# A gated recurrence with a feed-forward block: VectorE's work on other steps, h by one activation, kept_lo on VectorE in every step

## The chip, the cores and the metric

One Trainium2 chip, one of its cores. The metric is the device time of one execution in microseconds, lower is better. The engines are TensorE (PE; PEld is its weight load), VectorE (DVE), ScalarE (ACT), GpSimd (POOL) and SyncE (SP, which only issues DMAs here).

## The reference

Sixteen sequences of 256 positions with 256 features go through a recurrence with a gate, and then through a quantised feed-forward block, each with a residual:

```python
xn = layernorm(x)
for t in range(256):                      # over the sequence; 16 rows at a time
    r = decay * r + ctx[:, t] * ctx[:, t]
    inp = (xn[:, t] * r) @ Wi.T + bi
    gate = sigmoid(inp @ Wg.T + bg)
    blended = gate * state + (1 - gate) * inp
    state = tanh(blended @ A.T + inp @ Bm.T)
    attn[:, t] = state @ Wo.T + bo
x = x + attn
y = act_quant(layernorm(x))               # 127 steps of the row's largest absolute value
h = silu(y @ q(Wgate).T) * (y @ q(Wup).T) # 1024 wide
out = x + act_quant(h) @ q(Wdown).T
```

q() rounds weights to -1, 0 or 1 times their mean absolute value.

## The kernel before, in words

A tile is 8 positions of all 16 sequences, 128 rows; there are 32. Only the state's product with A has to go position by position. The loop `phase` therefore runs one tile's recurrence (`now`) in 8 steps s = 0 to 7, and between the steps does the work of neighbouring tiles: the input norm of the tile three ahead (`norm_tile`) and the scan over r, the transposes and r products of the tile two ahead (`next_tile`), the input and gate products of the tile one ahead (`front_tile`), and for the tiles behind the residual, the second norm and the quantisation (`back_tile`), the 1024-wide h (`h_tile`), and the down product and output (`last_tile`). Phases run from -3 to 34; 0 to 31 hold a recurrence. Each engine has its own program, written out by hand in this order and kept in step by semaphores, so an instruction that waits holds up all that stands behind it on its engine.

One step of the recurrence: `state` (ACT, L392) of the step before is multiplied with the step's `scaled_gate` twice, once into float16, `kept_hi` (DVE, L514), and once into float32, `kept` (L249). `kept_lo` (L253) is what the rounding lost, kept minus kept_hi. TensorE multiplies A, held as three bfloat16 parts, with kept_hi (12 small products) and then with kept_lo (8 more, both L725) into `z_bank`, and ScalarE takes tanh of that: the next state. kept and kept_lo are both made by `kept_parts` on GpSimd in seven steps, and on VectorE in step `KEPT_ON_VECTOR` = 3. In that step GpSimd makes `rstd2`, the second norm's factor (`reciprocal_root`, L317 and L319).

Behind each step's products stand TensorE's other products: with wi (L709, step 0), wg (L709, step 2), bm_sb (L716, step 3), a_sb times cand (L716, step 5), wo_sb (L792, step 1), the inner products into `g_bank` and `u_bank` (L730, steps 6, 7, 0, 1), transposes (L818, L826, L847) and the down products (L744).

VectorE's other work, by step, with the functions that the change touches: in step 7 the input norm `xn` (L695) and the first quarter of h; in steps 0 to 3 the rest of h. h is made in three passes. ScalarE writes the sigmoid of a half of `g_bank` (`sigmoid`, L378), VectorE multiplies it with g and its scale (`silu_part`, L527), and then quarter by quarter with `u_bank` (`up_quarter`, L537), and takes the largest absolute value (`max_part`, L546). In step 2 come `x2` and its statistics (L577 to L586), in step 3 `y`, in step 4 a row of very small operations up to `y_round` (L600 to L629), in step 5 `cand`, the statistics of the next input (L645, L656), the scan's first column (L654) and `ret`, in step 6 `gu_step`, `d_step`, the scan `r_run` (L679) and the output `x_out` (L689).

```python
            def kept_parts(eng, ops, tile, s):
                ops.tensor_tensor(kept[:, :, :], state_before(eng, tile, s), ...
                after(eng, kept_done[s], tile)
                after(eng, hi_done[s], tile)
                ops.tensor_tensor(kept_lo[:, :, :], kept[:, :, :], kept_hi[:, :, :], ALU.subtract)
```

Of the kernel before, what the change touches and what calls it, by code (L numbers as in the profile page):

```python
# [8 lines left out]
ALU = mybir.AluOpType  # L41
# [3 lines left out]
P = 128  # L45
# [13 lines left out]
SILU_PARTS = ((0,), (1,), (2, 3))  # L59
# [8 lines left out]
KEPT_ON_VECTOR = 3  # L68
# [15 lines left out]
def gated_recurrence_ffn(nc, x, ctx_t, wi, bi, wg, bg, a, bm, wo, bo, decay, w_gate, w_up, w_down, out):  # L84
    with ExitStack() as stack:
# [17 lines left out]
        bi_sb, bg_sb, decay_sb = (sb(n, [P, KB]) for n in ("bi_sb", "bg_sb", "decay_sb"))  # L103
# [80 lines left out]
        a_scaled, a_part_done, a_rest_done = sem("a_scaled"), sem("a_part_done"), sem("a_rest_done")  # L184
        w_summed, w_totalled, w_joined, w_meaned, w_scaled, w_rounded, w_clamped, w_ready = (
# [16 lines left out]
        g_done, u_done, sig_done = (sems(n, 2) for n in ("g_done", "u_done", "sig_done"))  # L202
        silu_done = sems("silu_done", len(SILU_PARTS))
# [7 lines left out]
        def active(tile):  # L211
            base, off = tile
            return not isinstance(base, int) or 0 <= base + off < TILES

        def after(eng, semaphore, tile, back_by=0):


            base, off = tile
            count = base + (off + 1 - back_by)
            if isinstance(count, int):  # L220
                count = min(count, TILES)
            if not isinstance(count, int) or count > 0:
                eng.wait_ge(semaphore, count)  # L223

        def after_dma(eng, pair_of_sems, tile, back_by=0):

            base, off = tile
            off -= back_by
            count = base * 8 + ((off - off % 2) * 8 + 16)
            if not isinstance(count, int) or count > 0:  # L230
                eng.wait_ge(pair_of_sems[off % 2], count)
# [26 lines left out]
        def _(sp):  # L258
            def load_front(tile):
                base, off = tile  # L260
                b = off % 2

                after(sp, xn_done, tile, 2)
                sp.dma_start(x_in[b][:, :], x[base + off, :, :]).then_inc(x_loaded[b], 16)
                after(sp, squared, tile, 2)
                sp.dma_start(ctx_in[b][:, :, :, :].rearrange("p k b t -> p (k b t)"),
                             ctx_t[base + off, :, :]).then_inc(ctx_loaded[b], 16)

            def phase(base, off):
# [29 lines left out]
        def _(pool):  # L299
# [21 lines left out]
            def phase(base, off):  # L321
                b = off % 2
# [575 lines left out]
```

## Time and profile before

| what | value |
|---|---|
| runs | 461.7, 462.5, 465.43 us; median 462.5 |
| the profiled execution | 463.7 us, its span 461.8 us |
| PE busy | 410.9 us, 89% of the span |
| DVE busy | 383.6 us, 83% |
| ACT busy | 232.0 us, 50% |
| POOL busy | 227.3 us, 49% |

The span goes from the first to the last instruction of the program, and 1.9 us of the execution lie outside it. The rows below are from the profiled execution, so that what is worked out from them stands beside 463.7 us. A timeline's row begins with its start in the span and its duration, both in us; "xN" merges neighbours of one kind. A busy PE is modelled, and does not say that PE is at its peak.

### The profile page before, as it was taken

What the parts mean: (1) busy time and instruction counts of PE and PEld (TensorE: products, weight loads), DVE (VectorE), ACT (ScalarE), POOL (GpSimd) and SP (SyncE); (2) the same over time, 40 slices, a digit from 0 to 9 for tenths busy, and PEclk for the clock granted to TensorE, in tenths of its full rate; (3) what the DMA queues carried; (4) which work ended last, traced back from release to release, by engine and by line L of the source; (5) the groups of instructions that cost most, each with busy time, mean ns of one, the idle gap of its engine ahead of it and who ended that gap; (6) DMA issues with size and microseconds to landing.
All of it is one profiled execution on the core that took longest, in us unless ns stands there. A gap on an engine that the chain in (4) does not pass through costs nothing. (4 is left out here: it accounts for less than half of the span.)

```text
span 461.8 us, 18602 instructions
## 1 busy us (share of the span) xinstructions
PE 410.9 (89%) x7112; PEld 365.2 (79%) x7174; DVE 383.6 (83%) x1408; ACT 232.0 (50%) x628; POOL 227.3 (49%) x650
## 2 busy tenths in 40 slices
PE   1789899999999999999999999999999999999843
PEld 0777778888888888888889888888888888888622
DVE  4675988898998888898899888889898888887663
ACT  2555455555455455555555545555545545555431
POOL 2244555555455545555544555555554554544310
PEclk9957999999999999999999999999999999999776
DMA  7801101111011111111011111111001111000000
GB/s 213 322 2 37 35 4 47 49 46 28 26 47 49 48 49 48 47 50 41 22 36 49 49 48 48 47 49 47 27 26 48 49 48 49 26 25 26 13 11 23
DMA packets 20248, 22.56 MB, mean 49 GB/s; under 512 B 2624, under 2 KB 19136, under 8 KB 19776
## 3 DMA queue, kind: packets, MB, share of 16 engines
q1 hardware_dynamic: 19584, 20.33, 14.2%
q8 instruction: 56, 0.92, 0.9%
q10 hardware_dynamic: 576, 1.05, 0.7%
q14 instruction: 32, 0.26, 0.2%
HBM read 17.17 MB, written 4.19 MB: 46 GB/s over the span
## 5 line engine op out<-in xcount | busy, mean ns | idle before, releaser
L392 ACT ACTIVATE state<-z_bank 128x32 f32<-128x32 f32 x256 | 50.6, 198 | 191.1 <-PE z_bank L725 187.2
L725 PEld LDWEIGHTS z_bank<-kept_hi,a_part 128*128 128x128 bf16 x3072 | 110.3, 96 | 26.3 <-DVE kept_hi L514 13.6
L725 PE MATMUL z_bank<-kept_hi,a_part 128*128 128x16 f16 x3072 | 115.5, 170 | 7.7 <-DVE kept_hi L514 6.1
L249 POOL TENSOR_TENSOR kept<-state,scaled_gate 128x32 f32<-128x32 f32 x224 | 59.2, 264 | 110.6 <-ACT state L392 110.1
L725 PE MATMUL z_bank<-kept_lo,a_part 128*128 128x16 f16 x2048 | 89.9, 170 | 16.1 <-POOL kept_lo L253 16.0
L253 POOL TENSOR_TENSOR kept_lo<-kept,kept_hi 128x32 f16<-128x32 f32 x224 | 75.2, 336 | 42.7 <-DVE kept_hi L514 32.6
L725 PEld LDWEIGHTS z_bank<-kept_lo,a_part 128*128 128x128 bf16 x2048 | 69.3, 96 | 19.8 <-POOL kept_lo L253 18.9
L527 DVE SCALAR_TENSOR_TENSOR h<-g_bank,gu_step,sig 128x256 f32<-128x256 f32 (+1 forms) x96 | 54.5, 568 | 15.7 <-ACT sig L378 15.7
L514 DVE TENSOR_TENSOR kept_hi<-state,scaled_gate 128x32 f16<-128x32 f32 x256 | 48.0, 187 | 22.9 <-ACT state L392 21.8
L537 DVE TENSOR_TENSOR h<-h,u_bank 128x256 f32<-128x256 f32 x128 | 53.2, 417 | 11.6 <-PE u_bank L730 11.3
L378 ACT ACTIVATE sig<-g_bank,gu_step 128x512 f32<-128x512 f32 x64 | 44.0, 688 | 10.2 <-PE g_bank L730 10.2
L546 DVE TENSOR_REDUCE h_max<-h 128x1 f32<-128x256 f32 (+1 forms) x96 | 48.4, 504 | 0.4 <-issue 0.3
L744 PE MATMUL down_bank<-w_q,hq_t 128*128 128x256 bf16 x256 | 44.3, 281 | 1.1 <-ACT hq_t L453 1.1
L317 POOL TENSOR_TENSOR var<-mv,eps 128x1 f32<-128x1 f32 x64 | 13.6, 212 | 57.4 <-DVE mv L586 44.0
L431 ACT ACTIVATE h_round<-h,h_scale 128x1024 f32<-128x1024 f32 x32 | 36.6, 1143 | 10.0 <-DVE h_scale L623 9.9
L709 PE MATMUL front<-ret,wi_sb 128*128 128x128 f32 x256 | 38.0, 294 | 1.6 <-DVE ret L663 1.5
L319 POOL TENSOR_TENSOR rstd<-var,minus_half 128x1 f32<-128x1 f32 x64 | 36.8, 575 | 5.0
L709 PE MATMUL front<-inp,wg_sb 128*128 128x128 f32 x256 | 37.9, 293 | 0.9 <-ACT inp L408 0.9
L716 PE MATMUL z_bank<-inp,bm_sb 128*128 128x128 f32 x256 | 38.0, 294 | 0.0
L716 PE MATMUL z_bank<-cand,a_sb 128*128 128x128 f32 x256 | 36.4, 286 | 0.0
L730 PE MATMUL g_bank<-w_q,yq_t 128*128 128x512 bf16 x96 | 32.1, 389 | 3.5 <-ACT yq_t L438 1.2
L709 PEld LDWEIGHTS front<-ret,wi_sb 128*128 128x128 f32 x256 | 32.6, 199 | 2.1 <-issue 2.1
(79 smaller groups left out, 749.7 us busy)
## 6 DMA issues: line engine op xcount, KB each, us to landing
x_in<-x SPq DMA_DIRECT2D x32, 128.0 KB, 2.2
ctx_in<-ctx_t SPq DMA_DIRECT2D x32, 128.0 KB, 2.5
x_res<-x SPq DMA_DIRECT2D x32, 128.0 KB, 2.4
out<-x_out SPq DMA_DIRECT2D x32, 128.0 KB, 1.7
w_f<-w_gate SPq DMA_DIRECT2D x1, 1024.0 KB, 5.1
w_f<-w_up SPq DMA_DIRECT2D x1, 1024.0 KB, 7.1
w_f<-w_down SPq DMA_DIRECT2D x1, 1024.0 KB, 9.2
wg_sb<-wg ACTq DMA_DIRECT2D x1, 256.0 KB, 3.6
```

What stands on the lines that cost most here:

```text
L249: ops.tensor_tensor(kept[:, :, :], state_before(eng, tile, s), scaled_gate[tile[1] % 2][:, :, s, :], ALU.mult).then_inc(kept_done[s], 1)
L253: ops.tensor_tensor(kept_lo[:, :, :], kept[:, :, :], kept_hi[:, :, :], ALU.subtract).then_inc(lo_done[s], 1)
L378: nc.scalar.activation(sig[:, n * HALF:(n + 1) * HALF], g_bank[n][:, :], ACT.Sigmoid, scale=step[:, 0:1]).then_inc(sig_done[n], 1)
L392: nc.scalar.activation(state[b][:, :, s, :], z[b][:, :, s, :], ACT.Tanh).then_inc(state_done[s], 1)
L514: nc.vector.tensor_tensor(kept_hi[:, :, :], state_before(dve, tile, s), scaled_gate[tile[1] % 2][:, :, s, :], ALU.mult).then_inc(hi_done[s ...
L527: nc.vector.scalar_tensor_tensor(h[:, at:to], g_bank[half][:, at - half * HALF:to - half * HALF], step[:, 0:1], sig[:, at:to], ALU.mult, A ...
L537: nc.vector.tensor_tensor(part, part, u_bank[n][:, at:at + QUARTER], ALU.mult).then_inc(up_done[q], 1)
L546: nc.vector.tensor_reduce(h_max[:, n:n + 1], h[:, at:to], AX.X, ALU.max, apply_absolute_value=True).then_inc(h_max_done[n], 1)
L709: last = nc.tensor.matmul(out_ps[:, n, :], weights[:, k, n * P:(n + 1) * P], moving[:, k, :], start=(k == 0), stop=(k == KB - 1))
L716: last = nc.tensor.matmul(z_bank[b][:, n * P:(n + 1) * P], weights[:, k, n * P:(n + 1) * P], moving[:, k, :], start=(start and k == 0), st ...
L725: last = nc.tensor.matmul(z[tile[1] % 2][:, n, s, :], a_part[part][:, k, n * P:(n + 1) * P], kept_part[:, k, :], start=False, stop=True, s ...
L744: last = nc.tensor.matmul(down_ps, hq_t[:, j, :], wdown_q[:, j, :], start=(j == 0), stop=(j == JB - 1))
```

## The change

- `KEPT_ON_VECTOR` becomes (3, 6): VectorE makes `kept` in steps 3 and 6, and GpSimd in the other six. `kept_lo` is made by VectorE in all eight steps, straight behind `kept_hi`, with a wait for `kept`.
- `sigmoid` and `silu_part` go. ScalarE writes Silu of each half of `g_bank` into `h` at once (`silu`), in the places where it wrote the sigmoid. `sig` is gone.
- The gate is written as `gate_tanh` = tanh of half its argument; sigmoid(v) is (tanh(v/2) + 1) / 2, so `scaled_gate` takes half of KEPT_UNIT as scale and bias, and `cand` is multiplied with `a_half`, A times one half. `a_half` and `bg_half` are made once.
- The statistics of the next input move from step 5 to the end of step 7 (`norm_statistics`), its factor on GpSimd from step 6 to step 0 of the next phase, and `xn` from step 7 to step 1 of the next phase (`normalise`), behind the third quarter of h. `x_out` moves from step 6 to step 7.
- Tiles are plain numbers in place of pairs (base, off); that changes no instruction. TensorE's order stays as it was.

```diff
-KEPT_ON_VECTOR = 3
+KEPT_ON_VECTOR = (3, 6)
...
-        def kept_parts(eng, ops, tile, s):
+        def kept_product(eng, ops, tile, s):
             ops.tensor_tensor(kept[:, :, :], state_before(eng, tile, s), scaled_gate[tile % 2][:, :, s, :],
                               ALU.mult).then_inc(kept_done[s], 1)
-            after(eng, kept_done[s], tile)
-            after(eng, hi_done[s], tile)
-            ops.tensor_tensor(kept_lo[:, :, :], kept[:, :, :], kept_hi[:, :, :], ALU.subtract).then_inc(lo_done[s], 1)
...
 # GpSimd
-                    if active(now) and s != KEPT_ON_VECTOR:
+                    if active(now) and s not in KEPT_ON_VECTOR:
...
-                        kept_parts(pool, nc.gpsimd, now, s)
+                        kept_product(pool, nc.gpsimd, now, s)
...
-                    if s == 6 and active(norm_tile):
-                        reciprocal_root(rstd1, var1, mv1, mv1_done, var1_done, rstd1_done, xn_done, norm_tile)
+                    if s == 0 and active(next_tile):
+                        reciprocal_root(rstd1, var1, mv1, mv1_done, var1_done, rstd1_done, xn_done, next_tile)
...
 # ScalarE
-            def sigmoid(tile, n, step):
+            def silu(tile, n, step):
                 after(act, g_done[n], tile)
                 after(act, gu_step_done, tile)
-                after(act, silu_done[n + 1], tile, 1)
-                nc.scalar.activation(sig[:, n * HALF:(n + 1) * HALF], g_bank[n][:, :], ACT.Sigmoid,
-                                     scale=step[:, 0:1]).then_inc(sig_done[n], 1)
+                after(act, h_round_done, tile, 1)
+                nc.scalar.activation(h[:, n * HALF:(n + 1) * HALF], g_bank[n][:, :], ACT.Silu,
+                                     scale=step[:, 0:1]).then_inc(silu_done[n], 1)
...
 # VectorE
-                if s == KEPT_ON_VECTOR:
-                    kept_parts(dve, nc.vector, tile, s)
+                if s in KEPT_ON_VECTOR:
+                    kept_product(dve, nc.vector, tile, s)
+                after(dve, kept_done[s], tile)
+                after(dve, hi_done[s], tile)
+                nc.vector.tensor_tensor(kept_lo[:, :, :], kept[:, :, :], kept_hi[:, :, :],
+                                        ALU.subtract).then_inc(lo_done[s], 1)
...
                     if s == 0 and active(h_tile):
                         up_quarter(h_tile, 0)
-                        silu_part(h_tile, 1, gu_step[b])
                         max_part(h_tile, 0)
                         up_quarter(h_tile, 1)
                     if s == 1 and active(h_tile):
                         max_part(h_tile, 1)
-                        silu_part(h_tile, 2, gu_step[b])
                         up_quarter(h_tile, 2)
+                    if s == 1 and active(next_tile):
+                        normalise(next_tile)
...
-                    if s == 6 and active(last_tile):
+                    if s == 7 and active(last_tile):
...
-                    if s == 7 and active(norm_tile):
-                        after(dve, rstd1_done, norm_tile)
...
-                    if s == 7 and active(back_tile):
-                        silu_part(back_tile, 0, gu_step[1 - b])
+                    if s == 7 and active(norm_tile) and p != FIRST_PHASE:
+                        norm_statistics(norm_tile)
```

VectorE before, from step 5 through step 7 of a phase (kept_hi stands at the head of each step; state_doneN is the tanh of step N):

```order
L514 TENSOR_TENSOR kept_hi<-state,scaled_gate 128x32 [waits state_done4]
L637 SCALAR_TENSOR_TENSOR cand<-gate,inp 128x256 [waits ac_done,inp_done,gate_done]
L645 BN_STATS stats<-x_in 128x6 [waits x_loaded0]
L654 COPY scan_in<-r_run 128x32 [waits stats1_done,xn_done,scanned]
L656 BN_AGGR mv<-stats 128x2
L663 TENSOR_TENSOR ret<-front,r_run 128x256 [waits wi_done,scanned,xn_t_done]
L514 TENSOR_TENSOR kept_hi<-state,scaled_gate 128x32 [waits state_done5]
L668 TENSOR_SCALAR gu_step<-w_mean,y_step 128x2
L672 TENSOR_SCALAR d_step<-h_clip,w_mean 128x1
L679 SCALAR_TENSOR_TENSOR r_run<-decay_mask,scan_in 128x288 [waits ret_done,carried,squared]
L689 SCALAR_TENSOR_TENSOR x_out<-down_bank,d_step,x_out 128x256 [waits x2_copied,d_step_done,down_done]
L514 TENSOR_TENSOR kept_hi<-state,scaled_gate 128x32 [waits state_done6]
```

and now, from the kept_hi of step 6:

```order
L475 TENSOR_TENSOR kept_hi<-state,scaled_gate 128x32 [waits state_done5]
L209 TENSOR_TENSOR kept<-state,scaled_gate 128x32 [waits state_done5]
L481 TENSOR_TENSOR kept_lo<-kept,kept_hi 128x32 [waits hi_done6,kept_done6]
L628 TENSOR_SCALAR gu_step<-w_mean,y_step 128x2
L632 TENSOR_SCALAR d_step<-h_clip,w_mean 128x1
L639 SCALAR_TENSOR_TENSOR r_run<-decay_mask,scan_in 128x288 [waits ret_done,carried,squared]
L475 TENSOR_TENSOR kept_hi<-state,scaled_gate 128x32 [waits state_done6]
L481 TENSOR_TENSOR kept_lo<-kept,kept_hi 128x32 [waits hi_done7,kept_done7]
L649 SCALAR_TENSOR_TENSOR x_out<-down_bank,d_step,x_out 128x256 [waits x2_copied,d_step_done,down_done]
L504 BN_STATS stats<-x_in 128x6 [waits x_loaded1]
L508 BN_AGGR mv<-stats 128x2 [waits stats1_done,xn_done]
```

The scan now stands behind its step's kept_lo, which stood on GpSimd; x_out and the input statistics stand in step 7, and step 5 has lost the statistics.

VectorE before, from step 1 to the head of step 3:

```order
L514 TENSOR_TENSOR kept_hi<-state,scaled_gate 128x32 [waits state_done0]
L546 TENSOR_REDUCE h_max<-h 128x1 [waits h_top_done,up_done1]
L527 SCALAR_TENSOR_TENSOR h<-g_bank,gu_step,sig 128x512 [waits sig_done1]
L537 TENSOR_TENSOR h<-h,u_bank 128x256 [waits silu_done2,u_done1]
L514 TENSOR_TENSOR kept_hi<-state,scaled_gate 128x32 [waits state_done1]
L537 TENSOR_TENSOR h<-h,u_bank 128x256 [waits silu_done2,u_done1]
L577 TENSOR_TENSOR x<-z_bank,x_res 128x256 [waits x2_copied,bo_added,wo_done]
L581 BN_STATS stats<-x 128x6 [waits x2_done]
L585 COPY stats_seen<-stats 128x1 [waits stats2_done]
L586 BN_AGGR mv<-stats 128x2
L514 TENSOR_TENSOR kept_hi<-state,scaled_gate 128x32 [waits state_done2]
```

and now:

```order
L475 TENSOR_TENSOR kept_hi<-state,scaled_gate 128x32 [waits state_done0]
L481 TENSOR_TENSOR kept_lo<-kept,kept_hi 128x32 [waits hi_done1,kept_done1]
L499 TENSOR_REDUCE h_max<-h 128x1 [waits h_top_done,up_done1]
L490 TENSOR_TENSOR h<-h,u_bank 128x256 [waits silu_done1,u_done1]
L514 TENSOR_SCALAR xn<-x_in,mv,rstd 128x256 [waits xn_t_done,rstd1_done]
L475 TENSOR_TENSOR kept_hi<-state,scaled_gate 128x32 [waits state_done1]
L481 TENSOR_TENSOR kept_lo<-kept,kept_hi 128x32 [waits hi_done2,kept_done2]
L490 TENSOR_TENSOR h<-h,u_bank 128x256 [waits silu_done1,u_done1]
L544 TENSOR_TENSOR x<-z_bank,x_res 128x256 [waits x2_copied,bo_added,wo_done]
L548 BN_STATS stats<-x 128x6 [waits x2_done]
```

xn now stands between the third quarter of h, which waits for u_done1, and the kept_hi of step 2; a kept_lo stands behind each kept_hi, and the pass with sig is gone.

GpSimd before, from step 6 to the head of the next phase:

```order
L249 TENSOR_TENSOR kept<-state,scaled_gate 128x32 [waits state_done5]
L253 TENSOR_TENSOR kept_lo<-kept,kept_hi 128x32 [waits hi_done6,kept_done6]
L317 TENSOR_TENSOR var<-mv,eps 128x1 [waits xn_done,mv1_done]
L319 TENSOR_TENSOR rstd<-var,minus_half 128x1 [waits var1_done]
L249 TENSOR_TENSOR kept<-state,scaled_gate 128x32 [waits state_done6]
L253 TENSOR_TENSOR kept_lo<-kept,kept_hi 128x32 [waits hi_done7,kept_done7]
L345 TENSOR_TENSOR x_res<-x_res,bo_sb 128x256 [waits res_loaded0]
```

and now, from step 5 to step 1:

```order
L209 TENSOR_TENSOR kept<-state,scaled_gate 128x32 [waits state_done4]
L209 TENSOR_TENSOR kept<-state,scaled_gate 128x32 [waits state_done6]
L301 TENSOR_TENSOR x_res<-x_res,bo_sb 128x256 [waits res_loaded0]
L209 TENSOR_TENSOR kept<-state,scaled_gate 128x32 [waits state_done7,scaled_gate_done]
L273 TENSOR_TENSOR var<-mv,eps 128x1 [waits xn_done,mv1_done]
L275 TENSOR_TENSOR rstd<-var,minus_half 128x1 [waits var1_done]
L209 TENSOR_TENSOR kept<-state,scaled_gate 128x32 [waits state_done0]
```

Each kept stands alone, step 6 has none, and the factor of the input norm stands behind the kept of step 0. ScalarE's list differs only in the functions and in the few instructions that are made once; there is one table load in either program, at the head.

## Rows read from the trace of the kernel before

**Rows 1.** Windows (us; busy PE, PEld, DVE, ACT, POOL; PEclk; DMA) of phases 17, 29.

```profile
245.09:257.95 12.86, 12.24 (x224) 11.06 (x226) 11.51 (x44) 6.78 (x20) 6.95 (x20) 1.00 0.20 61
398.88:411.08 12.20, 12.08 (x223) 11.00 (x224) 10.08 (x39) 6.47 (x18) 5.74 (x19) 1.00 0.10 27
```

**Rows 2.** Windows of L392 alone: phases 0 and 1, then 2 to 28.

```profile
20.31:50.65 30.34, 2.97 (x15) 0.72 0.10 28
50.65:398.88 348.23, 42.73 (x216) 1.00 0.14 42
```

**Rows 3.** Timeline of a step 6 and of ScalarE in step 7.

```profile
240.92 0.45 PE L725 MATMUL z_bank<-kept_hi,a_part 128*128 128x16 f16 x12
240.99 0.81 POOL L253 TENSOR_TENSOR kept_lo<-kept,kept_hi 128x32 f16<-128x32 f32 x1 [0.42 <-DVE kept_hi L514]
241.01 0.76 DVE L679 TENSOR_TENSOR_SCAN r_run<-decay_mask,scan_in 128x288 f32<-128x288 f32 x1
241.86 0.36 PE L725 MATMUL z_bank<-kept_lo,a_part 128*128 128x16 f16 x8 [0.50 <-POOL kept_lo L253]
...
242.71 0.69 ACT L378 ACTIVATE sig<-g_bank,gu_step 128x512 f32<-128x512 f32 x1 [0.25 <-PE g_bank L730]
...
243.64 0.20 ACT L392 ACTIVATE state<-z_bank 128x32 f32<-128x32 f32 x1 [0.24 <-PE z_bank L725]
```

**Rows 4.** Timeline of VectorE in steps 2 to 4, with one kept on POOL.

```profile
247.00 0.42 DVE L537 TENSOR_TENSOR h<-h,u_bank 128x256 f32<-128x256 f32 x1 [0.32 <-PE u_bank L730]
247.34 0.18 DVE L514 TENSOR_TENSOR kept_hi<-state,scaled_gate 128x32 f16<-128x32 f32 x1
...
247.86 0.42 DVE L577 TENSOR_TENSOR x<-z_bank,x_res 128x256 f32<-128x256 f32 x1
...
248.94 0.16 DVE L514 TENSOR_TENSOR kept_hi<-state,scaled_gate 128x32 f16<-128x32 f32 x1
249.02 0.18 DVE L249 TENSOR_TENSOR kept<-state,scaled_gate 128x32 f32<-128x32 f32 x1
...
249.24 0.19 DVE L253 TENSOR_TENSOR kept_lo<-kept,kept_hi 128x32 f16<-128x32 f32 x1
...
249.35 0.69 DVE L546 TENSOR_REDUCE h_max<-h 128x1 f32<-128x512 f32 x1
...
249.96 0.41 DVE L593 TENSOR_SCALAR y<-x,mv,rstd 128x256 f32<-128x256 f32 x1
...
250.29 0.18 DVE L514 TENSOR_TENSOR kept_hi<-state,scaled_gate 128x32 f16<-128x32 f32 x1
250.32 0.27 POOL L249 TENSOR_TENSOR kept<-state,scaled_gate 128x32 f32<-128x32 f32 x1 [0.40 <-ACT state L392]
250.39 0.15 DVE L600 TENSOR_REDUCE h_top<-h_max 128x1 f32<-128x3 f32 x1
...
251.36 0.39 DVE L629 TENSOR_SCALAR y_round<-y,y_scale 128x256 f32<-128x256 f32 x1
```

**Rows 5.** Timeline of TensorE: the first products of steps 2 to 5.

```profile
247.77 0.45 PE L725 MATMUL z_bank<-kept_hi,a_part 128*128 128x16 f16 x12
...
249.36 0.45 PE L725 MATMUL z_bank<-kept_hi,a_part 128*128 128x16 f16 x12
...
250.84 0.45 PE L725 MATMUL z_bank<-kept_hi,a_part 128*128 128x16 f16 x12
...
252.22 0.45 PE L725 MATMUL z_bank<-kept_hi,a_part 128*128 128x16 f16 x12
```

**Rows 6.** Timeline of the head, and of step 7 in phase 0.

```profile
9.24 0.43 DVE L645 BATCH_NORM_STATS2 stats<-x_in 128x6 f32<-128x256 f32 x1 [0.79 <-DMA x_in<-x]
...
33.73 0.54 POOL L249 TENSOR_TENSOR kept<-state,scaled_gate 128x32 f32<-128x32 f32 x1
```

**Rows 7.** Groups by line and form: busy us, mean ns, idle before.

```profile
L527 DVE SCALAR_TENSOR_TENSOR h<-g_bank,gu_step,sig 128x256 f32<-128x256 f32 x64 | 30.8, 481 | 15.7 <-ACT sig L378 15.7
L527 DVE SCALAR_TENSOR_TENSOR h<-g_bank,gu_step,sig 128x512 f32<-128x512 f32 x32 | 23.8, 742 | 0.0
```

More of the change, by code:

```diff
@@ L211, in active @@
         def active(tile):
-            base, off = tile
-            return not isinstance(base, int) or 0 <= base + off < TILES
+            return 0 <= tile < TILES
         def after(eng, semaphore, tile, back_by=0):
[L218 to L222, printed above, removed]
+            count = min(tile + 1 - back_by, TILES)
+            if count > 0:
                 eng.wait_ge(semaphore, count)
         def after_dma(eng, pair_of_sems, tile, back_by=0):
[L227 to L231, printed above, removed]
+            tile -= back_by
+            if tile >= 0:
+                eng.wait_ge(pair_of_sems[tile % 2], 16 * (tile // 2 + 1))
         def phases(phase):
             for p in range(FIRST_PHASE, END_PHASE):
-                phase(0, p)
+                phase(p)
         def state_before(eng, tile, s):
-            b = tile[1] % 2
+            b = tile % 2
             if s == 0:
@@ L534, in up_quarter @@
                 after(dve, u_done[n], tile)
-                after(dve, silu_done[min(q, len(SILU_PARTS) - 1)], tile)
+                after(dve, silu_done[n], tile)
                 part = h[:, q * QUARTER:(q + 1) * QUARTER]
@@ L547, in max_part, with norm_statistics, normalise, phase @@
                                         apply_absolute_value=True).then_inc(h_max_done[n], 1)
-            def phase(base, off):
-                b = off % 2
-                now, front_tile, next_tile, norm_tile = (base, off), (base, off + 1), (base, off + 2), (base, off + 3)
-                back_tile, h_tile, last_tile = (base, off - 1), (base, off - 2), (base, off - 3)
+            def norm_statistics(tile):
+                after_dma(dve, x_loaded, tile)
+                nc.vector.bn_stats(stats1[:, :], x_in[tile % 2][:, :]).then_inc(stats1_done, 1)
+                after(dve, xn_done, tile, 1)
+                after(dve, stats1_done, tile)
+                nc.vector.bn_aggr(mv1[:, :], stats1[:, :]).then_inc(mv1_done, 1)
+            def normalise(tile):
+                after(dve, rstd1_done, tile)
+                after(dve, xn_t_done, tile, 1)
+                nc.vector.tensor_scalar(xn[:, :], x_in[tile % 2][:, :], mv1[:, 0:1], rstd1[:, :], ALU.subtract,
+                                        ALU.mult).then_inc(xn_done, 1)
+            def phase(p):
+                b = p % 2
+                now, front_tile, next_tile, norm_tile = p, p + 1, p + 2, p + 3
+                back_tile, h_tile, last_tile = p - 1, p - 2, p - 3
                 for s in range(STEPS):
@@ L724, in step_products @@
                         for k in range(KB):
-                            last = nc.tensor.matmul(z[tile[1] % 2][:, n, s, :], a_part[part][:, k, n * P:(n + 1) * P],
+                            last = nc.tensor.matmul(z[tile % 2][:, n, s, :], a_part[part][:, k, n * P:(n + 1) * P],
                                                     kept_part[:, k, :], start=False, stop=True, skip_group_check=True)
@@ L785, in phase @@
                     if s == 1 and active(back_tile):
[L786 removed]
+                        if p == 1:
                             pe.wait_ge(attn_w[4], 16)
```

159 lines of the change are left out of this document (71 added, 88 removed).

## The prediction

> **What bounds the kernel now.** Begin with the windows [rows 1]. A phase takes 12.86 us, and TensorE is busy for 12.24 of them; VectorE has 11.51, ScalarE and GpSimd about half. So the recurrence does not wait for itself: behind each step's products TensorE's queue holds enough other products to cover the tanh and the next kept_hi. Phase 29, the first without a norm_tile, has the same products and takes 12.20 us, with TensorE busy 12.08. There lies a gap of 0.66 us a phase, and the timeline of step 6 shows where [rows 3]. TensorE starts on kept_hi at 240.92. Without a wait the 12 products hand over to those with kept_lo after 0.30 us; here these begin at 241.86, 0.64 late, 0.06 behind the end of a kept_lo that took GpSimd 0.81 us. The scan on VectorE started 0.02 later than that kept_lo and ended 0.03 before it: GpSimd stood until VectorE had finished reading. In phase 29 there is no scan, and the 0.64 is missing from the time. The other seven steps are set by TensorE's own queue, with VectorE close behind.
>
> That the scan and kept_lo exclude each other is what the Trainium skill says too (SBUF — State Buffer, "SBUF: two separate sides": VectorE with two SBUF inputs and GpSimd take one pair of ports by an exclusive lock). The same rule also speaks against the change, see the second rival.
>
> **The change, part by part**, for one phase, with times of [rows 4, 5], where steps 2 to 5 begin at TensorE at 247.77, 249.36, 250.84 and 252.22.
>
> Step 6: kept and kept_lo move to VectorE and stand ahead of the scan. In step 3 they stand so already: kept_lo starts 0.30 behind the start of its kept_hi and takes 0.19, together 0.49, where TensorE needs it 0.30 behind its own start, itself at least 0.24 behind the start of kept_hi. On time, if kept_hi is; the stall of 0.64 goes. What is late next is VectorE: it pays for kept_lo in seven more steps. A kept_lo holds VectorE's queue from the end of kept_hi (or of GpSimd's kept, if that is later) plus 0.04 until 0.11 later, when the next instruction starts. GpSimd's kept ends some 0.34 behind a state's end, so with kept_hi at once behind the state, some 0.3 us of the queue go; with kept_hi late, some 0.22. Removed are the three passes with sig, less 0.08 of overlap each: 0.40, 0.40 and 0.66, 1.46 us [rows 7]. Seven kept_lo cost 1.7 to 2.2. So VectorE's sum does not fall, and the order decides.
>
> Step 2 is the place. The third quarter of h starts at 247.00 because it waits for u_bank, whose product TensorE makes behind step 1. That stays. Now xn stands behind it: the quarter passes on after 0.34 (247.00 to 247.34), a pass of xn's kind after 0.33 (249.96 to 250.29). kept_hi starts at 247.67, ends at 247.85, and TensorE follows 0.06 later, at 247.91, where it was ready at 247.77: **0.14 late**.
>
> Step 3: kept_lo at 247.89, the fourth quarter at 248.00, x2 at 248.34 (0.34 on), the next kept_hi 1.08 behind x2 as in the rows (247.86 to 248.94), thus at 249.42. It ends at 249.58, TensorE starts at 249.64. Its own queue, 0.14 late, would be ready at 249.50: **0.14 more**.
>
> Step 4: kept_lo at 249.72 (0.30), the long maximum at 249.83, y at 250.44 (0.61), kept_hi at 250.77 (0.33), done at 250.95. TensorE is ready at 250.84 + 0.28 = 251.12. Not late.
>
> Step 5: kept_lo at 250.99, h_top at 251.10, y_round at 252.07 (0.97), kept_hi at 252.38 (0.39 less 0.08), done 252.57, TensorE at 252.63, ready at 252.22 + 0.28 = 252.50: **0.13 late**.
>
> Behind that VectorE recovers, since the input statistics are gone from step 5 and x_out from step 6, while steps 7, 0 and 1 have room where the sig passes stood and waited. The sum is 0.41 us a phase. I put a phase at 12.20 + 0.41 = 12.61, against 12.86 now: 0.25 less. Both ends of this: nothing late, 0.66 less; twice as late, 0.16 more.
>
> Phases 2 to 28 are 27, 348.23 us now [rows 2], 12.90 each, since a few contain hiccups, which I leave in: 27 x 0.25 = **-6.8**. Phase 29 has no scan to free and still has an xn: +0.4; the two after it together +0.1: **+0.5**.
>
> Phases 0 and 1 take 30.34 us [rows 2], at a mean granted clock of 0.72, so for part of it TensorE runs at the lower of its two levels, 1.2 GHz. VectorE rounds and clamps the weights there, passes of 128x1024, and GpSimd stands behind them as behind the scan: kept took 0.54 instead of 0.27, beginning late [rows 6]. With kept_lo on VectorE, no such pass starts before kept is ready. Four or five steps gain 0.4 to 1.3 us each and one or two lose 0.2: I take **-2.0**, an estimate from these rows, between -3.5 and +1.
>
> The head: ret of tile 0 no longer stands behind the statistics of tile 1, for which VectorE waited 0.79 us for a DMA [rows 6]; but the splitting of A, with one more pass for a_half, then bounds. I take **-0.7**, between -1.5 and +0.5.
>
> The tail: behind the last state there is no recurrence to fill, and h of the last two tiles is made on the chain. The two sig passes behind the first quarter, 0.48 and 0.74, with 0.1 of waiting and less the overlap, go from each: 1.1 us, twice, **-2.2**; at least half of it, since h waits for Silu in any case.
>
> The other edits cost nothing in time: tanh for sigmoid in the gate, half scales (same passes); x_in lands 2 us after its issue and is read a phase later; the factor of the input norm on GpSimd in step 0, 0.8 us, ends before step 1's kept.
>
> Sum: -6.8 + 0.5 - 2.0 - 0.7 - 2.2 = -11.2, from 463.7 to 452.5. The profiled execution is 1.2 above the median of the runs, so the forecast is **451.3 us**.
>
> **The rivals.** First, VectorE keeps up: if the passes overlap more than my spacings say, or the hiccups of some phases were locks too and go, up to 0.3 a phase more is gained: 27 x 0.3 = 8, so 443 to 448. For it: VectorE's windows leave 1.35 us idle. Against: three of the late steps follow directly from spacings in the rows.
>
> Second, GpSimd's kept now holds up VectorE. In steps 4 and 5 it starts while y and y_round still run. If these hold it as the scan did, and if kept_hi, with its two inputs, does too, kept of step 5 ends 0.2 behind kept_hi (252.57), kept_lo starts 0.22 later, and its products 0.15 late; with half that in another step, 0.2 a phase, 6 us: 457. For it: the scan's row. Against: kept at 250.32 ran beside y and kept_hi in 0.27.
>
> Third, nothing gained: VectorE is late by the whole 0.64. That takes lateness in steps 7 or 0 too, from the statistics and x_out that move there, another 0.25 a phase; with less in the head and in phases 0 and 1: 460 to 464.
>
> Fourth, slower: Silu takes longer than the sigmoid. Its place is step 7, where the sigmoid takes 0.69 us and the next tanh, behind it on ScalarE, then waits 0.24 for TensorE [rows 3]; so a pass of up to 0.93 fits. What goes beyond adds to 31 phases. It decides from about 1.4 us, twice the sigmoid's time; at 1.5, +0.57 x 31 = 17.7: 469. Against: the passes of ScalarE in these rows cost by size; tanh and sigmoid stood side by side without a reload.
>
> The skill (ScalarE: Activation LUTs, "Table sets") lists tanh with sigmoid and does not name Silu's set; a different set would mean a reload at each change. A reload at every change, of over 1 us each, four a phase, would be over 120 us. The changed program's list of instructions has one table load, so I leave 1% for it.
>
> **How the numbers follow.** Forecast as worked (448 to 455) 0.50; VectorE keeps up 0.15; kept holds VectorE (455 to 459.5) 0.20; nothing gained 0.10; Silu slower or reloads 0.05. One per cent is 4.6 us, about what a measurement of this kernel can tell from no change. Faster by more means under 457.9: 0.50 + 0.15 + three quarters of 0.20 = 0.80. Within 1%: 0.05 + 0.10, with a little of the last, 0.15. Slower: 0.05. The range leaves out the ends of the first rival and the third and fourth: 445 to 459.5.
>
> **What would show it.** Right: in step 6 no wait of TensorE for kept_lo, and the scan starting behind it; phases of 12.5 to 12.7; TensorE idle before kept_hi in steps 2, 3 and 5 by 0.1 to 0.15 each, released by VectorE; GpSimd's kept near 0.27 everywhere; Silu near 0.69; in the tail 1.1 us less between the first quarter and the last maximum. Wrong: TensorE waiting for kept_lo in other steps (second rival), for kept_hi in steps 7 or 0 (third), tanh starting late behind Silu in step 7 (fourth), or phases of 12.2 (first).

## The result and the profile after

| what | before | after |
|---|---|---|
| median | 462.7 us (4 runs, 461.7 to 465.43) | 481.03 us (4 runs, 480.25 to 482.89) |
| ratio after / before | | 1.0392, 95% from 1.0347 to 1.0437 |
| profiled execution, span | 463.7, 461.8 us | 480.84, 479.0 us |

The changed kernel is 3.9% slower; I had forecast 451.3 us. The windows of after, over the same stretches as [rows 1, 2]: first phase 17 from the tanh of its step 0 to that of the next phase, and phase 29 from the last tanh of phase 28 to its own last, as [rows 1] has them (us; busy PE, PEld, DVE, ACT, POOL; PEclk; DMA share, GB/s), then the tanh alone over phases 0 and 1 and phases 2 to 28.

```profile
254.18:267.73 13.55, 13.11 (x226) 10.85 (x226) 12.06 (x49) 6.82 (x19) 4.45 (x12) 1.00 0.15 40
415.74:429.29 13.55, 13.12 (x225) 10.85 (x224) 11.24 (x46) 6.51 (x19) 4.45 (x12) 1.00 0.08 22
...
19.23:47.68 28.45, 2.95 (x15) 0.70 0.12 31
47.68:415.74 368.06, 42.58 (x217) 1.00 0.14 39
```

The loss sits in the steady phases. The head is 1.1 us shorter (first tanh at 19.23, was 20.31), phases 0 and 1 are 1.9 shorter (28.45, was 30.34), the tail is 2.2 shorter (479.0 less the last tanh at 455.55, was 461.8 less 436.16). Phases 2 to 28 are 19.8 longer (368.06, was 348.23), the last three 2.5. Together +17.2, as the spans have it. A phase takes 13.55 where 12.61 was forecast, and phase 29, the one without a scan, takes as long as the others: what costs here is not the scan. TensorE's 13.11 look busier than the 12.24 of before with the same products; a busy PE is modelled, and takes in part of its waits. In the rows of step 4 below, the products with kept_hi end at 274.25 and those with kept_lo start at 274.40: 0.15 idle, for products that come 0.30 late.

Where in the phase? The distance from the end of one tanh to the end of the next, in us, median of phases 3 to 30:

| step | 0 | 1 | 2 | 3 | 4 | 5 | 6 | 7 |
|---|---|---|---|---|---|---|---|---|
| before | 1.44 | 1.68 | 1.69 | 1.59 | 1.48 | 1.38 | 2.22 | 1.38 |
| after | 1.48 | 1.64 | 1.83 | 1.81 | 1.79 | 1.62 | 1.65 | 1.73 |
| forecast, difference | 0 | 0 | +0.14 | +0.14 | 0 | +0.13 | -0.64 | 0 |
| measured, difference | +0.04 | -0.04 | +0.14 | +0.22 | +0.31 | +0.25 | -0.57 | +0.35 |

Steps 4 and 7 were to cost nothing, and cost the most. First the step that went as forecast: timeline of step 6 after, beside [rows 3].

```profile
277.19 0.19 DVE L481 TENSOR_TENSOR kept_lo<-kept,kept_hi 128x32 f16<-128x32 f32 x1
...
277.38 0.45 PE L679 MATMUL z_bank<-kept_hi,a_part 128*128 128x16 f16 x12
...
277.55 0.75 DVE L639 TENSOR_TENSOR_SCAN r_run<-decay_mask,scan_in 128x288 f32<-128x288 f32 x1
277.68 0.34 PE L679 MATMUL z_bank<-kept_lo,a_part 128*128 128x16 f16 x8
```

TensorE goes on with kept_lo 0.30 behind its start, and the scan stands behind. Now VectorE, GpSimd and TensorE in step 4, and on into step 5, of the same phase:

```profile
273.08 0.41 DVE L560 TENSOR_SCALAR y<-x,mv,rstd 128x256 f32<-128x256 f32 x1
...
273.29 0.32 POOL L209 TENSOR_TENSOR kept<-state,scaled_gate 128x32 f32<-128x32 f32 x1 [0.24 <-ACT state L347]
...
273.41 0.24 DVE L475 TENSOR_TENSOR kept_hi<-state,scaled_gate 128x32 f16<-128x32 f32 x1
273.57 0.72 POOL L292 TENSOR_TENSOR x_out<-x,ones 128x256 f32<-128x256 f32 x1
273.76 0.58 DVE L481 TENSOR_TENSOR kept_lo<-kept,kept_hi 128x32 f16<-128x32 f32 x1
273.80 0.45 PE L679 MATMUL z_bank<-kept_hi,a_part 128*128 128x16 f16 x12
274.26 0.14 DVE L567 TENSOR_REDUCE h_top<-h_max 128x1 f32<-128x3 f32 x1
...
274.40 0.36 PE L679 MATMUL z_bank<-kept_lo,a_part 128*128 128x16 f16 x8
...
275.22 0.34 DVE L596 TENSOR_SCALAR y_round<-y,y_scale 128x256 f32<-128x256 f32 x1
...
275.48 0.19 DVE L475 TENSOR_TENSOR kept_hi<-state,scaled_gate 128x32 f16<-128x32 f32 x1
275.72 0.46 PE L679 MATMUL z_bank<-kept_hi,a_part 128*128 128x16 f16 x12
```

kept_lo takes 0.58 us instead of 0.19. It begins at 273.76, GpSimd's copy for x_out began at 273.57, and the two end at 274.34 and 274.29: kept_lo is finished 0.05 behind the pass, as GpSimd's kept_lo was finished behind the scan in [rows 3], with the roles exchanged. TensorE gets to kept_lo 0.60 behind its start instead of 0.30. In step 5 kept_hi starts at 275.48, 0.48 behind the tanh's end (274.80 and 0.20), where it had been 0.03. Little of that is the pass's doing: in the first experiment, where nothing holds kept_lo, kept_hi of step 5 still starts 0.44 behind (median). VectorE's own queue is that full.

The same rows hold a smaller encounter. kept_hi takes 0.24 instead of 0.18 and ends at 273.65, 0.04 behind GpSimd's kept, which takes 0.32 here and 0.25 in step 5, and ends 0.12 behind VectorE's y (273.08 and 0.41).

Step 7, the same with the bias added to x_res:

```profile
278.34 0.26 POOL L209 TENSOR_TENSOR kept<-state,scaled_gate 128x32 f32<-128x32 f32 x1 [3.02 <-ACT state L347]
...
278.56 0.73 POOL L301 TENSOR_TENSOR x_res<-x_res,bo_sb 128x256 f32<-128x256 f32 x1
278.64 0.71 DVE L481 TENSOR_TENSOR kept_lo<-kept,kept_hi 128x32 f16<-128x32 f32 x1
278.76 0.45 PE L679 MATMUL z_bank<-kept_hi,a_part 128*128 128x16 f16 x12
...
279.40 0.36 PE L679 MATMUL z_bank<-kept_lo,a_part 128*128 128x16 f16 x8 [0.19 <-DVE kept_lo L481]
```

The last row's "<-DVE kept_lo" is the trace's own word that TensorE stood for it. Both passes are in the kernel before too, as long (0.73 us each). There kept_lo stood on GpSimd ahead of them, in the same queue; it could not meet them. Taking it off that queue let them start earlier in the step, straight behind kept: 0.37 and 0.30 behind the tanh's end instead of 0.63 and 0.64 (medians).

The groups and waits of after say it for the whole program: kept_lo's mean is 299 ns (192 where nothing holds it), and TensorE's weight load waits 60 times for kept_lo, 16.1 us. It also waits 129 times for kept_hi, 49.5 us, which in the kernel before were 44 times and 13.6 us. With the passes made to wait, the waits for kept_lo are gone, and those for kept_hi stay (129, 45.8 us): these belong to VectorE's fuller queue.

```profile
L481 DVE TENSOR_TENSOR kept_lo<-kept,kept_hi 128x32 f16<-128x32 f32 x256 | 76.6, 299 | 24.4 <-DVE kept L209 0.4
...
L334 ACT ACTIVATE h<-g_bank,gu_step 128x512 f32<-128x512 f32 x64 | 44.0, 687 | 10.5 <-PE g_bank L684 10.3
```

```profile
PEld z_bank L679 <- DVE kept_hi L475: 49.5, 129, 1.0
...
PEld z_bank L679 <- DVE kept_lo L481: 16.1, 60, 0.3
PE z_bank L679 <- DVE kept_lo L481: 8.9, 49, 0.2
```

A second, smaller thing: in steps 0, 1, 2, 4 and 5, where kept_hi ends last, kept_lo starts 0.10 behind its end (275.48, 0.19, then 275.77). In steps 3, 6 and 7, where kept ends last, it starts 0.04 behind that (278.34, 0.26, then 278.64). The code waits for kept first and for kept_hi second. So the 0.10 is there where the wait that is fulfilled last also stands last.

So theory A, on record before the first run: GpSimd's two passes hold kept_lo in steps 4 and 7, at about 0.7 us a phase, and the order of the two waits costs a further 0.1. The rivals: B, VectorE simply has too much to do, and the wait's order or the queue makes the loss; C, the Silu pass or the moved statistics make it.

### The profile page after: what moved, and what is told of

Same layout as the page of the kernel before. It is cut to its first block and busy times, and to the rows that moved or that the text cites. A ratio compares the mean times of both kernels' runs of the same rounds, so it can differ in the third digit from the quotient of the medians.

```text
span 479.0 us, 18540 instructions
## 1 busy us (share of the span) xinstructions
PE 436.4 (91%) x7174; PEld 359.4 (75%) x7174; DVE 401.5 (84%) x1569; ACT 232.9 (49%) x629; POOL 145.0 (30%) x394
## 5 line engine op out<-in xcount | busy, mean ns | idle before, releaser
L679 PEld LDWEIGHTS z_bank<-kept_hi,a_part 128*128 128x128 bf16 x3072 | 103.3, 96 | 55.5 <-DVE kept_hi L475 49.5
L209 POOL TENSOR_TENSOR kept<-state,scaled_gate 128x32 f32<-128x32 f32 x192 | 51.2, 267 | 221.6 <-ACT state L347 217.8
L481 DVE TENSOR_TENSOR kept_lo<-kept,kept_hi 128x32 f16<-128x32 f32 x256 | 76.6, 299 | 24.4 <-DVE kept L209 0.4
L679 PEld LDWEIGHTS z_bank<-kept_lo,a_part 128*128 128x128 bf16 x2048 | 69.3, 96 | 16.1 <-DVE kept_lo L481 16.1
L334 ACT ACTIVATE h<-g_bank,gu_step 128x512 f32<-128x512 f32 x64 | 44.0, 687 | 10.5 <-PE g_bank L684 10.3
L684 PE MATMUL u_bank<-w_q,yq_t 128*128 128x512 bf16 x128 | 44.5, 392 | 0.0
L684 PE MATMUL g_bank<-w_q,yq_t 128*128 128x512 bf16 x128 | 39.4, 390 | 0.6 <-ACT yq_t L398 0.6
L273 POOL TENSOR_TENSOR var<-mv,eps 128x1 f32<-128x1 f32 x64 | 12.2, 191 | 90.0 <-DVE mv L553 77.6
L670 PE MATMUL z_bank<-cand,a_half 128*128 128x128 f32 x256 | 38.7, 296 | 0.2 <-DVE cand L604 0.2
L670 PEld LDWEIGHTS z_bank<-cand,a_half 128*128 128x128 f32 x256 | 32.6, 200 | 1.9 <-DVE cand L604 0.4
```

Of the source, the lines that this page charges most:

```text
L334: nc.scalar.activation(h[:, n * HALF:(n + 1) * HALF], g_bank[n][:, :], ACT.Silu, scale=step[:, 0:1]).then_inc(silu_done[n], 1)
L481: nc.vector.tensor_tensor(kept_lo[:, :, :], kept[:, :, :], kept_hi[:, :, :], ALU.subtract).then_inc(lo_done[s], 1)
L670: last = nc.tensor.matmul(z_bank[b][:, n * P:(n + 1) * P], weights[:, k, n * P:(n + 1) * P], moving[:, k, :], start=(start and k == 0), st ...
L679: last = nc.tensor.matmul(z[tile % 2][:, n, s, :], a_part[part][:, k, n * P:(n + 1) * P], kept_part[:, k, :], start=False, stop=True, skip ...
L684: return nc.tensor.matmul(ps[:, :], yq_t[:, k, :], weights[:, k, n * HALF:(n + 1) * HALF], start=(k == 0), stop=(k == KB - 1))
```

## The experiments

All ratios are to the kernel before on the same chip, with a 95% interval; the median of the kernel before was 462.7 to 463.33 us in the four sets of runs. "A phase" is the commonest distance between the last tanh of two phases (phase 18, for the windows shown).

**GpSimd's two passes wait for kept_lo.**

```diff
                     if s == 4 and active(h_tile):
...
+                        if active(now):
+                            after(pool, lo_done[4], now)
                         nc.gpsimd.tensor_tensor(x_out[b][:, :], x2[b][:, :], ones[:, :],
...
+                        after(pool, lo_done[7], now)
                         nc.gpsimd.tensor_tensor(x_res[b][:, :], x_res[b][:, :], bo_sb[:, :],
```

> The changed kernel, with two waits more: GpSimd starts its 128x256 passes (x_out copy in step 4, x_res in step 7) only when VectorE's kept_lo of that step is done. Theory A (these passes, which now follow kept at once, shut VectorE's kept_lo out): kept_lo takes 193 ns in steps 4 and 7 instead of 583 and 707, TensorE no longer waits for it there, a phase falls from 13.6 to about 12.75 us, the time from 481 to about 455. Theory B (VectorE simply has too much to do, whoever holds what): 476 to 481.

Measured: 459.32 us, ratio 0.9915 (0.9882 to 0.9948), a phase 12.85, kept_lo 192 ns in the mean. Two added waits, no work changed, and 21.7 us go: step 4 takes 1.48 and step 7 1.38, as in the kernel before. The time is 4 us above what was expected (a phase 0.10 above). Its step 4:

```profile
260.14 0.19 DVE L484 TENSOR_TENSOR kept_lo<-kept,kept_hi 128x32 f16<-128x32 f32 x1
...
260.28 0.16 DVE L570 TENSOR_REDUCE h_top<-h_max 128x1 f32<-128x3 f32 x1
260.36 0.41 DVE L573 TENSOR_REDUCE y_max<-y 128x1 f32<-128x256 f32 x1
...
260.51 0.72 POOL L294 TENSOR_TENSOR x_out<-x,ones 128x256 f32<-128x256 f32 x1 [0.52 <-DVE kept_lo L484]
```

The pass now runs beside y_max, which reads one tensor, and neither is longer for it (0.41 and 0.72).

**The two waits of kept_lo exchanged.**

```diff
-                after(dve, kept_done[s], tile)
                 after(dve, hi_done[s], tile)
+                after(dve, kept_done[s], tile)
```

> The changed kernel with the two waits of kept_lo in the other order (kept_hi first, kept second). Theory A: kept_lo starts 34 ns behind kept_hi instead of 104 in steps 1, 2, 4, 5; in steps 4 and 7 it still ends with GpSimd's pass. 0.07 to 0.1 us a phase, 478. Theory B: the same 0.07 in each of four steps all count, 0.3 us a phase, 472.

Measured: 475.68 us, 1.0279 (1.0235 to 1.0323), a phase 13.47. Step 4 and step 5:

```profile
269.15 0.72 POOL L292 TENSOR_TENSOR x_out<-x,ones 128x256 f32<-128x256 f32 x1
...
269.29 0.63 DVE L481 TENSOR_TENSOR kept_lo<-kept,kept_hi 128x32 f16<-128x32 f32 x1
...
271.06 0.18 DVE L475 TENSOR_TENSOR kept_hi<-state,scaled_gate 128x32 f16<-128x32 f32 x1
...
271.27 0.19 DVE L481 TENSOR_TENSOR kept_lo<-kept,kept_hi 128x32 f16<-128x32 f32 x1
```

Step 7, where kept ends last:

```profile
273.83 0.26 POOL L209 TENSOR_TENSOR kept<-state,scaled_gate 128x32 f32<-128x32 f32 x1 [2.93 <-ACT state L347]
...
274.05 0.73 POOL L301 TENSOR_TENSOR x_res<-x_res,bo_sb 128x256 f32<-128x256 f32 x1
274.20 0.64 DVE L481 TENSOR_TENSOR kept_lo<-kept,kept_hi 128x32 f16<-128x32 f32 x1 [0.22 <-POOL kept L209]
```

Step 5's kept_lo starts 0.03 behind kept_hi instead of 0.10. In step 7 the exchange works the other way: kept_lo starts 0.11 behind kept, where after has 0.04. In step 4 it starts 0.04 earlier too (0.51 behind the tanh's end in the median, was 0.56), and gains nothing: it ends at 269.92, 0.05 behind the pass's 269.87, and 1.14 behind the tanh's end, was 1.14. In step 7 a start 0.07 later also has the same end, 1.08 behind the tanh's. An end that does not move with the start is what a lock makes, and a full queue does not. The time lies half-way between what A and B expected; the phase, 0.08 shorter, is what A expected (0.07 to 0.1) and not B's 0.3. All of it is in step 6, 1.56 instead of 1.65.

**Both.** The two edits above together.

> Both edits together. Theory A: 0.15 to 0.25 us a phase under the first, as now the late steps 3 and 5 are on the path: 448 to 451. Theory B: 470 to 474.

Measured: 455.88 us, 0.9833 (0.9792 to 0.9874), a phase 12.71; 5 to 8 us above what was expected, of which 4 were missing in the first experiment already. The exchange itself takes 0.14 off a phase, just under the 0.15 to 0.25 expected. Step 3 gains nothing, at 1.80: there VectorE makes kept last, and kept's wait now stands last too; its kept_lo starts 0.11 behind kept (257.97 and 0.18, then 258.26), where after has 0.04 (272.15 and 0.18, then 272.37). The exchange moves the 0.07 from some steps to others.

The third experiment's rows, then those of after:

```profile
257.97 0.18 DVE L209 TENSOR_TENSOR kept<-state,scaled_gate 128x32 f32<-128x32 f32 x1
...
258.26 0.19 DVE L484 TENSOR_TENSOR kept_lo<-kept,kept_hi 128x32 f16<-128x32 f32 x1
```

```profile
272.15 0.18 DVE L209 TENSOR_TENSOR kept<-state,scaled_gate 128x32 f32<-128x32 f32 x1
272.37 0.19 DVE L481 TENSOR_TENSOR kept_lo<-kept,kept_hi 128x32 f16<-128x32 f32 x1
```

**Half of each pass.** x_out is copied, and the bias added to x_res, for 128 of the 256 columns: half of the residual and of the bias is left out of the result.

```diff
-nc.gpsimd.tensor_tensor(x_out[b][:, :], x2[b][:, :], ones[:, :],
+nc.gpsimd.tensor_tensor(x_out[b][:, 0:P], x2[b][:, 0:P], ones[:, 0:P],
...
-nc.gpsimd.tensor_tensor(x_res[b][:, :], x_res[b][:, :], bo_sb[:, :],
+nc.gpsimd.tensor_tensor(x_res[b][:, 0:P], x_res[b][:, 0:P], bo_sb[:, 0:P],
```

> The changed kernel with GpSimd's two passes of steps 4 and 7 on 128 columns instead of 256; half of the residual is left out. GpSimd's 128x32 takes 0.26, 128x256 0.73, so 128 columns about 0.45. Theory A: kept_lo ends some 0.05 behind the shorter pass, at 0.3 us less, and is then hardly late: about 13.0 us a phase, 460. If kept_lo were slow by itself or by what VectorE reads, it keeps 583 and 707 ns, and the time 481.

Measured: 462.71 us, 1.0008 (0.9983 to 1.0033), a phase 13.01.

```profile
265.62 0.45 POOL L294 TENSOR_TENSOR x_out<-x,ones 128x128 f32<-128x128 f32 x1
...
265.81 0.31 DVE L483 TENSOR_TENSOR kept_lo<-kept,kept_hi 128x32 f16<-128x32 f32 x1
```

**The x_out pass with one input.** The copy was a product with ones; here it is a plain copy.

```diff
-nc.gpsimd.tensor_tensor(x_out[b][:, :], x2[b][:, :], ones[:, :],
-                        ALU.mult).then_inc(x2_copied, 1)
+nc.gpsimd.tensor_copy(x_out[b][:, :], x2[b][:, :]).then_inc(x2_copied, 1)
```

> The changed kernel with GpSimd's x_out pass of step 4 as a copy with one input, instead of a product with ones. If any pass of GpSimd on SBUF shuts kept_lo out, kept_lo of step 4 ends about 0.05 behind the copy, however long that is (0.3 to 0.7 us: 472 to 481 us). If it takes two inputs on GpSimd to hold VectorE, kept_lo of step 4 takes 193 ns with the copy still running, 471.

Measured: 469.46 us, 1.0136 (1.0101 to 1.0171), a phase 13.20.

```profile
266.94 0.39 POOL L292 COPY x_out<-x 128x256 f32<-128x256 f32 x1
...
267.15 0.23 DVE L480 TENSOR_TENSOR kept_lo<-kept,kept_hi 128x32 f16<-128x32 f32 x1
```

With the full pass, the half pass and the copy, GpSimd is busy for 0.72, 0.45 and 0.39 us, kept_lo for 0.58, 0.31 and 0.23, and each time it ends 0.05 behind GpSimd (274.34 to 274.29; 266.12 to 266.07; 267.38 to 267.33). The one-input copy holds it as the two-input pass does, though by only 0.04 us (233 to 236 ns in 29 of the 30 phases from 2 on, 192 where nothing holds it); step 4's loss goes because the copy is short.

**kept_lo back on GpSimd**, but in steps 3 and 6, where VectorE makes kept.

```diff
                         kept_product(pool, nc.gpsimd, now, s)
+                        after(pool, kept_done[s], now)
+                        after(pool, hi_done[s], now)
+                        nc.gpsimd.tensor_tensor(kept_lo[:, :, :], kept[:, :, :], kept_hi[:, :, :], ...
...
                     kept_product(dve, nc.vector, tile, s)
-                after(dve, kept_done[s], tile)
...
+                    after(dve, kept_done[s], tile)
```

> The changed kernel with kept_lo back on GpSimd behind kept in six steps; steps 3 and 6 stay wholly on VectorE; Silu and all moves stay. Theory A: no pass of GpSimd stands between kept and kept_lo, VectorE has 1.7 to 2.2 us a phase less; only step 2 is late (0.14): 12.35 us a phase, 447. If it is Silu or the moved passes that cost the time, it stays at 470 or above.

Measured: 446.33 us, 0.9629 (0.9589 to 0.9668), a phase 12.43. All else in the change is kept, so the rest of it is worth having: the edit that this undoes costs 34.7 us. What remains is step 2, 1.92 long, 0.23 over the kernel before where 0.14 was expected; there xn stands between the third quarter and kept_hi.

**The same, and xn ahead of the third quarter of h in step 1**, so that VectorE does it while it waits for u_bank.

```diff
                         max_part(h_tile, 1)
-                        up_quarter(h_tile, 2)
                     if s == 1 and active(next_tile):
                         normalise(next_tile)
+                    if s == 1 and active(h_tile):
+                        up_quarter(h_tile, 2)
```

> The run before with kept_lo on GpSimd (446.3), and xn ahead of the third quarter of h, where VectorE waits for u_bank. If xn behind that wait is what makes step 2 late, the phase falls from 12.43 to 12.20 to 12.25, 440. If VectorE were full all over, no change: 446.

Measured: **439.58 us**, 0.949 (0.9462 to 0.9517), faster than both kernels. Its phase 18:

```profile
242.66:254.86 12.20, 12.08 (x223) 11.00 (x224) 10.61 (x42) 6.78 (x20) 5.92 (x18) 1.00 0.15 46
```

12.20, with TensorE busy 12.08, is what phase 29 of before took in [rows 1]: as far as the windows show, TensorE's own products now set the pace, with no step late for VectorE or GpSimd (0 to 7: 1.44, 1.69, 1.69, 1.59, 1.48, 1.38, 1.56, 1.38).

**xn ahead, with both edits of the third experiment.** kept_lo stays on VectorE.

> The changed kernel with GpSimd's waits, the waits of kept_lo swapped, and xn ahead of the third quarter of h. Steps 2 and 3 no longer late, step 5 less: 12.3 to 12.4 us a phase instead of 12.71, 444. If kept_lo on VectorE is too much whatever the order: 452 or more.

Measured: 445.75 us, 0.9626 (0.9583 to 0.9669), a phase 12.40. So even with nothing to hold it, kept_lo on VectorE is 6.2 us worse than on GpSimd, most of it in step 5 (1.54 against 1.38): that much of B is true, and it is the smaller part.

**Before, with step 6's kept and kept_lo on VectorE**, and nothing else.

```diff
-KEPT_ON_VECTOR = 3
+KEPT_ON_VECTOR = (3, 6)
...
-                if s == KEPT_ON_VECTOR:
+                if s in KEPT_ON_VECTOR:
                     kept_parts(dve, nc.vector, tile, s)
```

> The kernel before with one part of the change: kept and kept_lo of step 6 on VectorE too, nothing else moved. If the scan's hold on GpSimd's kept_lo costs the 0.64 us of step 6, that stall goes, and VectorE, which has x_out, the scan, xn and the sig pass there, comes 0.3 late in step 7: 12.5 us a phase, 454. If the stall has another cause: 462 or more.

Measured: 457.07 us, 0.9869 (0.9824 to 0.9915), a phase 12.66. The scan's lock is off with this small edit (step 6: 1.58); 0.44 comes back in step 7 (1.82), where kept_hi stands behind scan and x_out. I had expected 0.3 there, and 454 us. Its step 7 also shows GpSimd's order of before: kept_lo first, the pass behind.

```profile
264.51 0.28 POOL L253 TENSOR_TENSOR kept_lo<-kept,kept_hi 128x32 f16<-128x32 f32 x1 [0.56 <-DVE kept_hi L514]
...
264.75 0.72 POOL L345 TENSOR_TENSOR x_res<-x_res,bo_sb 128x256 f32<-128x256 f32 x1
```

**Before, with the Silu pass and the gate by tanh** alone.

```diff
-nc.scalar.activation(sig[:, n * HALF:(n + 1) * HALF], g_bank[n][:, :], ACT.Sigmoid,
+nc.scalar.activation(h[:, n * HALF:(n + 1) * HALF], g_bank[n][:, :], ACT.Silu,
...
-                        silu_part(h_tile, 1, gu_step[b])
...
-                        silu_part(h_tile, 2, gu_step[b])
```

> The kernel before with h by one Silu pass (and the gate by tanh), nothing else moved. The phases keep their 12.86, which the scan's stall sets, and the tail loses 2.2 us: 461. If the sig passes were on the path in the phases: under 457.

Measured: 460.86 us, 0.994 (0.9917 to 0.9962), a phase 12.85 as before: VectorE has 1.40 us a phase less to do (10.11 busy in phase 17, was 11.51), and the commonest phase is no shorter, since step 6 waits for the scan's lock and not for VectorE's queue. Silu costs nothing, and the moved passes were all there in the run at 446 us: C is out.

```profile
268.71 0.81 POOL L254 TENSOR_TENSOR kept_lo<-kept,kept_hi 128x32 f16<-128x32 f32 x1 [0.41 <-DVE kept_hi L521]
268.74 0.75 DVE L684 TENSOR_TENSOR_SCAN r_run<-decay_mask,scan_in 128x288 f32<-128x288 f32 x1
```

**Before, with kept_lo on VectorE in all steps**: the edit to kept_lo and KEPT_ON_VECTOR alone, no Silu and no moved work.

```diff
-            ops.tensor_tensor(kept_lo[:, :, :], kept[:, :, :], kept_hi[:, :, :], ALU.subtract).then_inc(lo_done[s], 1)
...
                 if s in KEPT_ON_VECTOR:
                     kept_parts(dve, nc.vector, tile, s)
+                after(dve, kept_done[s], tile)
+                after(dve, hi_done[s], tile)
+                nc.vector.tensor_tensor(kept_lo[:, :, :], kept[:, :, :], kept_hi[:, :, :], ...
```

> The kernel before with the other part of the change alone: kept_lo on VectorE in all steps and kept in steps 3 and 6, with the sig passes and everything else where it was. VectorE then has some 13.5 us a phase to do, and GpSimd's passes shut kept_lo out as in the changed kernel: 14.3 us a phase or more, 500. If the moves and Silu saved nothing that matters: 481.

Measured: 504.68 us, 1.0899 (1.0868 to 1.093), a phase 14.27. The change's other parts thus make good 23.7 of the 41.9 us that this one costs. In step 7 the scan and x_out now keep kept_hi late enough to meet the pass itself, and it ends 0.05 behind it:

```profile
290.09 0.73 POOL L342 TENSOR_TENSOR x_res<-x_res,bo_sb 128x256 f32<-128x256 f32 x1
290.37 0.50 DVE L511 TENSOR_TENSOR kept_hi<-state,scaled_gate 128x32 f16<-128x32 f32 x1
290.93 0.46 PE L726 MATMUL z_bank<-kept_hi,a_part 128*128 128x16 f16 x12 [0.46 <-DVE kept_hi L511]
```

## Why the prediction was wrong

**The step that failed** is "a kept_lo holds VectorE's queue from the end of kept_hi (or of GpSimd's kept) plus 0.04 until 0.11 later", applied to steps 4 and 7: step 4 was "Not late", and "steps 7, 0 and 1 have room". I took kept_lo's 0.19 from step 3 [rows 4], where GpSimd has no pass over 256 columns, and carried it to all steps. I moved kept_lo onto VectorE without asking what GpSimd would do in the time that it no longer spent on it. It starts its next pass 0.3 sooner, and that pass holds kept_lo. Price: 0.70 a phase (13.55 to 12.85 with the two waits added; 0.31 in step 4, 0.35 in step 7), shown by undoing it, by halving the passes and by shortening one.

I had the rule in hand. The Trainium skill (SBUF — State Buffer, "SBUF: two separate sides") says that whichever of the two engines starts first keeps the ports for the whole instruction. I weighed it for GpSimd's small kept against VectorE's passes, my second rival, and not for GpSimd's 0.73 us passes against kept_lo. The rival's sign was right and its place was wrong. What it described does happen in step 4, where kept takes 0.32 beside y and kept_hi then 0.24, but the first experiment has the same there (0.32, 0.24) and its step 4 is not late; in the other steps kept takes 0.25 to 0.26. At 457 it was also 24 us short.

The traces agree with the rule in both directions, the held instruction ending behind the other. On who came first they agree for the passes, which start 0.08 and 0.19 ahead of kept_lo. In [rows 3] they don't bear it out: GpSimd's kept_lo starts 0.02 ahead of the scan by the record and still is the one that stands, so starts as close as that do not tell who will be held.

**The other steps.** Step 6: forecast -0.64, was -0.57; right. Step 2: +0.14, right, with xn as its cause (both experiments with xn ahead take it away: 1.69 again). Step 3: +0.14, was +0.22; kept_lo's start 0.10 behind kept_hi, not 0.04, pushes VectorE's queue by 0.07 already in step 2. With the waits exchanged the products with kept_hi start 0.07 earlier in step 3 (0.81 behind the tanh's end, was 0.89), and those with kept_lo lose it again (0.40 behind them, was 0.33). Step 5: +0.13, was +0.25; without the lock 0.20, and with the waits exchanged too 0.16. Added up without both disturbances, a phase is 12.71 against the 12.61 forecast, so the queue arithmetic of steps 2 to 5 was sound to 0.1.

**Head, phases 0 and 1, tail**: -0.7, -2.0 and -2.2 forecast, -1.1, -1.9 and -2.2 measured. These hold in the one execution; phases 0 and 1, the stretch at the lower clock, spread from 26.0 (the first experiment) to 29.8 (kept_lo back on GpSimd) among the variants of the changed kernel, so that agreement is partly luck. The sum failed in the steady phases: 27 at -0.25 were -6.8, and at +0.73 in the mean were +19.8; the last three, +0.5, were +2.5 by the same cause.

**The rivals.** "VectorE keeps up" fell. "Nothing gained" had VectorE late in steps 7 and 0; it was late in 0 by 0.04, and step 7's loss is the lock. "Silu slower" fell: 687 ns against the sigmoid's 0.69 in [rows 3]. My only rival on the slower side was about ScalarE, with 0.05; the slower outcome came from the very edit whose cover I had costed at nothing.

## What to carry to other kernels

When an instruction leaves a queue, look at what moves up in that queue, and whether that now overlaps the instruction on its new engine; on VectorE and GpSimd, list for each step every two-input VectorE instruction on the critical path against every GpSimd pass, in both directions, with who starts first. Long GpSimd passes belong behind a wait for the small urgent instruction; two such waits gave back 21.7 us here. Where an instruction stands beside a wait matters, and not only the sum of the work: xn put ahead of a waiting instruction instead of behind it was worth 6.7 us (446.33 to 439.58).

## What the runs showed of the hardware

- A GpSimd pass holds a two-input VectorE instruction until 0.05 us behind its own end: kept_lo 0.58 and 0.71 us instead of 0.19, kept_hi 0.50 instead of 0.19. The small kept seems to do it too (kept_hi 0.24 in step 4, ending 0.04 behind kept), and kept itself takes 0.32 beside y instead of 0.25; no run took these two apart. A one-input copy on GpSimd (0.39 us) holds it as well. A one-input VectorE reduction beside the same pass kept its 0.41.
- Exchanging two waits ahead of an instruction changes its start: 0.03 to 0.04 behind the end of what it waits for longest when that wait stands first, 0.10 to 0.11 when it stands last. I had not expected a price for the order, and no run shows where it arises.
- On GpSimd the plain copy of 128x256 takes 0.39 us, the same copy written as a product with ones 0.72. On 128 columns the product still takes 0.45.
